# Order of the projections and of the gated state in the own half of a linear-recurrence layer

**Profiler page.** The page is one execution under the profiler, slowest core; times in us unless marked ns, Lnnn a source line. Parts: engine busy times, 40 slices in busy tenths (PEclk is TensorE's granted clock), DMA queues, the critical chain, the costliest instruction groups (busy, mean ns, idle before and its releaser), DMA issues.

```text
span 447.3 us, 7310 instructions; the slowest of 8 cores (446.0 to 447.3 us)
## 1 busy us (share of the span) xinstructions
PE 434.5 (97%) x2314; PEld 208.5 (47%) x2314; DVE 296.0 (66%) x483; ACT 167.3 (37%) x182; POOL 212.4 (47%) x242
## 2 busy tenths in 40 slices
PE   8899999999999999998999999999999999999996
PEld 3464444445444444444445545455454444444443
DVE  1739564465555789996786766867756556664676
ACT  1885554454443522113523515325152142122330
POOL 1664101166666325564746754566663553655210
PEclk9999999999999999999999999999999999999999
DMA  7989952657785812213114133211214112112014
GB/s 203 238 185 176 225 137 53 158 140 171 184 167 163 261 70 96 91 52 93 49 48 140 33 111 96 94 48 49 94 48 141 47 49 94 46 52 71 29 43 188
DMA packets 15957, 49.58 MB, mean 111 GB/s; under 512 B 2202, under 2 KB 2202, under 8 KB 15920
## 3 DMA queue, kind: packets, MB, share of 16 engines
q1 hardware_dynamic: 9072, 31.51, 21.9%
q0 software_dynamic: 6272, 15.52, 17.3%
q10 hardware_dynamic: 576, 2.10, 1.6%
HBM read 47.32 MB, written 8.39 MB: 125 GB/s over the span
## 4 chain that ended last, share of the span: by engine, by line
PE 86%; DMA 5%; DVE 4%; issue 2%; POOL 1%; ACT 1%; SPq 0%; DVEq 0%; POOLq 0%; ACTq 0%
PE PS L359 55%; PE PS L493 12%; PE PS L513 12%; PE PS L327 3%; DMA XT<-x_pre 2%; DMA XR<-x_pre 2%; PE PS L343 2%; ACT lnc L795 1%; PE PS L351 1%; PE PS L474 1%; DVE bn L593 1%; PE PS L457 1%; DVE bn L594 1%; POOL SQ L947 0%; DVE yT L672 0%
## 5 line engine op out<-in xcount | busy, mean ns | idle before, releaser
L359 PE MATMUL PS<-lnT,WV 128*128 128x512 bf16 x496 | 115.0, 379 | 0.6 <-DVE KP L743 0.6
L359 PE MATMUL PS<-lnT,WK 128*128 128x512 bf16 x496 | 115.1, 379 | 0.0
L829 ACT ACTIVATE TH<-PS 128x512 f32<-128x512 f32 x32 | 19.1, 596 | 166.4 <-PE PS L359 166.4
L359 PEld LDWEIGHTS PS<-lnT,WK 128*128 128x128 bf16 x496 | 47.7, 98 | 59.8 <-issue 4.3
L359 PEld LDWEIGHTS PS<-lnT,WV 128*128 128x128 bf16 x496 | 47.9, 98 | 56.0 <-issue 1.1
L359 PE MATMUL PS<-lnT,WR 128*128 128x512 bf16 x256 | 60.5, 379 | 0.0
L493 PE MATMUL PS<-WO,yT 128*128 128x512 bf16 x256 | 57.8, 379 | 0.0
L513 PE MATMUL PS<-WF,ln2T 128*128 128x512 bf16 x256 | 57.7, 379 | 0.0
L924 POOL TENSOR_TENSOR rs<-ve,kconst 128x1 f32<-128x1 f32 x32 | 17.8, 558 | 68.7 <-DVE ve L598 68.7
L795 ACT ACTIVATE lnc<-XT,nb,rs 128x1024 bf16<-128x1024 f32 x27 | 33.4, 1238 | 43.7 <-POOL nb L927 43.7
L750 DVE TENSOR_TENSOR_SCAN STA<-dec,carry,KP 128x512 f32<-128x512 f32 x32 | 45.1, 1411 | 5.5 <-DVE KP L743 5.5
(11 more groups left out here) (101 smaller groups left out, 486.6 us busy)
## 6 DMA issues: line engine op xcount, KB each, us to landing
XT<-x_own SPq DMA_DIRECT2D x18, 512.0 KB, 5.2
XR<-x_own SPq DMA_DIRECT2D x14, 512.0 KB, 3.8
out<-X SPq DMA_DIRECT2D x14, 512.0 KB, 2.7
XT<-x_pre SPq DMA_DIRECT2D x10, 512.0 KB, 8.4
X<-WfT POOLq DMA_DIRECT2D x8, 512.0 KB, 4.1
WK<-WkT POOLq DMA_DIRECT2D x8, 256.0 KB, 12.0
WV<-WvT POOLq DMA_DIRECT2D x8, 256.0 KB, 12.9
WR<-WrT POOLq DMA_DIRECT2D x8, 256.0 KB, 5.6
```

Of the source, the lines that this page charges most:

```text
L359: ins = e.matmul(psum, W[:, m * 1024 + kc * 128: m * 1024 + (kc + 1) * 128], lnT[:, o:o + 512], start=(kc == 0), stop=(kc == 7))
L829: e.activation(out=TH[i % 2][:], in_=bank(0), func=AF.Tanh, scale=0.5).then_inc(a_th, 1)
```

**Old kernel.**

- time, median of 3 runs (lowest to highest): 449.69 us (449.19 to 452.32)
- time of the profiled execution: 448.84 us
- its span on the slowest core (core 6): 447.3 us
- busy: TensorE, VectorE, GpSimd, ScalarE: 434.5, 296.0, 212.4, 167.3 us
- TensorE's share of the chain that ended last: 86%
- granted TensorE clock, all cores: 0.999 to 1.000 of full speed

**Task.**

```python
h = layernorm(x)
r = sigmoid(h @ Wr.T); k = h @ Wk.T; v = h @ Wv.T
dec = sigmoid(decay); scale = exp(t * log(dec))
state = cumsum(k * v / clip(scale, 1e-10), axis=time) * scale
y = rmsnorm(r * state) * ln_w
x = x + y @ Wo.T
x = x + layernorm(x) @ (W + up_aux @ lora_up @ lora_down @ down_aux).T + b
```

**Modification.** In each own step TensorE makes the projections in the order K, R, V instead of K, V, R; the transpose of step 0 and the last low-rank product (step 9) move to between R and V. VectorE calls `gate(i)` right behind the scan of the same step in every step, ahead of `low_rank(i)` and of `sum_squares(g)`; the counter `done` goes.

```diff
                 proj(bank(6), WK, m, 4 + b).then_inc(p_k, 1)
-                if i >= 1:
-                    e.wait_ge(v_uv, 16 + i)
-                proj(bank(7), WV, m, 4 + b).then_inc(p_v, 1)
-                if i == 0:
-                    turn(own_chunk(i))
-                if i == 9:
-                    low_rank(9)
                 if b == 0:
                     e.wait_ge(d_wr[m], 16)
                 if i >= 1:
                     e.wait_ge(a_th, i)
                 proj(bank(0), WR, m, 4 + b).then_inc(p_r, 1)
+                if i == 0:
+                    turn(own_chunk(i))
+                if i == 9:
+                    low_rank(9)
+                if i >= 1:
+                    e.wait_ge(v_uv, 16 + i)
+                proj(bank(7), WV, m, 4 + b).then_inc(p_v, 1)
                 if i > 0 and own_chunk(i) is not None:
                     turn(own_chunk(i))
...
-            done = 0
             for i in range(NO):
...
-                if i > done:
-                    gate(done)
-                    done += 1
                 e.wait_ge(p_v, 16 + i + 1)
...
                                      op0=ALU.mult, op1=ALU.add).then_inc(v_st, 1)
+
+                gate(i)
                 if i < 10:
                     low_rank(i)
                 if b >= 1 and m % 2 == 1:
                     g = (b - 1) * 4 + m // 2
-                    if g == 0:
-
-                        gate(done)
-                        sum_squares(g)
-                    else:
-                        sum_squares(g)
-                        gate(done)
-                    done += 1
+                    sum_squares(g)
                     residual(g)
```

**Outcome.** Slower: a run takes 0.82% more time than it did.

The changed kernel takes 454.26 us (median) where the kernel before takes 449.69 us. The ratio of the compared runs is 1.0082, with a 95% interval from 1.0060 to 1.0104: 3.7 us slower by the ratio. The forecast of 448.9 us and its range of 447.5 to 451.2 us missed it, on the other side of the old time.

A forecast was written before the change was run, and what follows sets the result against it. The prediction took TensorE to bound the own steps; up to 1.67 us of idle time won against about 0.8 us of new wait gave about -0.8 us, so 448.9 us, with a range of 447.5 to 451.2 us.

The forecast's parts named there:

- TensorE bounds the own steps: Own steps: TensorE is always busy in a 30 us stretch, so reordering wins at most its idle time, up to 1.67 us.
- The 1.08 us before the transpose: Around steps 9 to 11: TensorE's 1.08 us wait for a normalised chunk should go, as earlier gates let GpSimd square sooner.
- The 0.59 us before the V projection of step 11: TensorE's 0.59 us wait for VectorE to read the last V should go, with R between K and V.
- A new wait of 0.8 us: Step 9: bank 4 comes free for the column sums after about 4.6 us, costing about 0.8 us of new wait.
- Later odd steps just fit: Later odd steps: `sum_squares` ends some 3.6 us behind V, feed-forward needs it after more than 3.62 us; no loss.
- The strongest rival: Odd steps: squares stretch scan and gate, eleven feed-forward products wait about 0.5 us each, 454.5 us; slower by over 1%: 0.08.

**Why the prediction was wrong.**

The main cause of the slower time: in the first block of the own half (own steps 0 to 7, 512 positions) VectorE has no room for the new order. In each of these steps TensorE makes the projections K, V and R, and VectorE makes the products with K and V, the scan, the gate (which joins the scan's result with tanh of R) and a low-rank addition to W. GpSimd's squares run beside it there and stretch scan and gate, in the old order to 2.37 and 0.68 us, in the new one to 1.75 and 1.51 us (alone they take 1.28 and 0.69 us). The old order just fitted, 5.60 us of VectorE in a step that TensorE makes in 5.82 us; the new one needs 6.11 us, 0.2 us more in scan and gate and 0.3 us more in gaps between instructions that now wait for the one just ahead of them. So VectorE falls behind, with all its work of a step but the product with K standing behind V, now the last projection. At the end of that chain the transpose of the chunk in step 9 waits 3.10 us instead of 1.08, and six of eight cores then run some 3.4 us at half clock. With the squares of that block cut to 8 of 512 positions, and everything else of the change in place, the kernel took 449.81 us, 0.86 us less than the kernel before on the same chip: VectorE then had 1.09 us to spare in each step. That kernel has less for GpSimd to do as well, and the old order was not run with the squares cut: the 0.86 us are less than the 1.08 us of wait that cut squares might take from the old order too, so whether the new order by itself is faster stays open.

Point by point:

- **TensorE bounds the own steps, and the change cannot win more than its idle time of 1.67 us.** Right. TensorE's busy time did not move (434.5 and 434.9 us), and behind step 11 its stretches were full as before.
- **The 1.08 us before the transpose go, since gates formed a step earlier let GpSimd square earlier.** This is the step that failed. GpSimd's square of step 6 was not waiting for the gate: in its queue, ahead of it, stood the load of a part of W that waits for VectorE's low-rank addition of step 7. That addition now has V (a projection later), the scan and the gate ahead of it. Against the start of step 8's K projection it began at 1.13 us before and at 4.17 us after; with the squares cut, at 2.63 us. So 1.5 us of its delay come with the order itself, and 1.5 us more since beside the squares VectorE falls behind. The scale of the chunk, behind two more squares in that queue, came at 12.56 us instead of 9.84 us. Formed between those two squares, it let the transpose wait for 0.56 us only, and the kernel took 450.69 us, 1.0029 times the kernel before.
- **The 0.59 us before the V projection of step 11 go.** Right: the wait is not in the list of the changed kernel, and from the column sums to the first feed-forward product it takes 0.5 us less.
- **A new wait of 0.8 us stands before the column sums.** Right in mechanism, but hidden: behind a transpose that comes 3.1 us late the low-rank addition is done in time. Where the transpose's wait was taken away it appeared, with 0.93 us (scale moved ahead) and 0.56 us (squares cut).
- **Later odd steps just fit.** Right: no wait for the sums was seen there, and from the first to the last feed-forward product the time is that of before within 0.1 us.
- **The strongest rival: GpSimd's squares meet scan and gate and stretch them.** The right mechanism in the wrong place. It was priced for the eleven odd steps of the later blocks; it counted in block 0, where VectorE was busy for 18.45 of 20 us (170 to 190 us) before the change and had no room. That its 454.5 us lie close to the measured 454.26 us is chance: none of its eleven waits is seen. The forecast itself was made with the length that scan and gate have alone, though scans of 2.37 us stood in the timeline of the kernel before.
- **No term for the clock.** The sum took idle time at its own length. The wait of 3.1 us let the granted clock fall to 0.50 on six of eight cores, and those took 4.4 to 5.1 us instead of 3.2 to 3.5 us from the output projection to the column sums. With matmuls of zeros in the wait the same wait cost 1.3 us less (452.19 us).

The account: +2.0 us before the transpose, +0.9 us before three K projections, -0.6 us before V, +1.3 us by the clock make 3.6 us; the ratio says 3.7.

By parts: with TensorE's order changed alone the kernel took 450.91 us (ratio 1.0030), with VectorE's order alone 452.85 us (1.0066). The gate's new place is the larger part. Behind the start of step 8's K projection the low-rank addition of step 7 began at 1.13 us before, 2.12 us with TensorE's order alone, 3.49 us with VectorE's order alone and 4.17 us with both: each order delays it.

What the trace shows of the overlap agrees with the Trainium skill: its page "GPSIMD Engine Reference", section 1 (Specifications), says that GpSimd shares its SBUF interfaces with VectorE and that VectorE instructions with two SBUF inputs contend for them. Scan and gate read two tensors in SBUF and are stretched; the product with V, which reads one in SBUF and one in PSUM, kept its 0.69 us beside such an addition (on core 1 of the changed kernel it starts at 199.69 us, the addition of 1.27 us at 199.67 us).

**What to carry to other kernels.**

Where a stage has an engine that is hardly ever idle, as VectorE here (18.45 of 20 us busy), cost its instructions at the length that they have in that stage, beside the engine that runs at the same time, and ask after a move which instruction of the other engine they now meet. An order that lets one engine be fed sooner helps only if that feed is what the queue behind it waits for: read the queue of the third engine, instruction by instruction, up to what it waits for. A wait of 2 to 3 us on TensorE had a second price here in the clock behind it, and in the profiled executions the slowest of the eight cores was each time among those that paid it.

**What was not expected of the hardware.**

- The clock's fall is not the same on all cores for the same wait. In the profiled executions, after 3.1 us of idle time before the transpose six of eight cores fell to half clock, after 2.09 us (TensorE's order alone) four, after 2.35 us (VectorE's order alone) two, after 1.08 us (before) none. What decides it between cores was not tried.
- GpSimd's addition of a square, 1.26 us beside a scan, took 2.01 us when it reached from the scan into the gate: both engines lose in the overlap. Mostly the instruction that starts second is the longer for it: the scan that begins at 190.26 us inside a square (189.87 to 190.92 us), the addition that begins at 191.06 us inside that scan, the gate that begins at 192.12 us inside that addition. The scan of before is an exception: it began 0.02 us ahead of the addition and was stretched all the same. Scan and gate together lost nearly the same in both orders (3.05 us before, 3.26 us after, 1.97 us without the squares): a move within VectorE's order shifted the overlap and did not avoid it.
